# A windowed attention in a fused post-norm block: each unit's product with V one unit later than its scores, with eight exponentials per unit

### Which function is being tuned?

```python
def attn_layer(x, Wqkv, qs, ksc, Wo):      # 16 heads of 64
    q, k, v = split(x @ Wqkv)
    q, k = l2norm(q) * qs, l2norm(k) * ksc
    q, k = rotary(q), rotary(k)
    # windows of 32 tokens; each sees itself and the window before (64 keys)
    sim = einsum('bhwie,bhwje->bhwij', q, look(k)) * 8.0
    sim = where(mask, -finfo.max, sim)
    out = einsum('bhwij,bhwje->bhwie', softmax(sim, -1), look(v))
    return merge_heads(out) @ Wo
def ffn_layer(x, ...):
    a, gate = split(layernorm(x) @ W1 + b1)
    return a * gelu(gate) @ W2 + b2
for i in range(6):
    x = attn_layer(shift_tokens(x), ...) + x
    x = ffn_layer(shift_tokens(x), ...) + x
```

### Which lines change?

Turning the probabilities and the product with V move from unit n-2 to unit n-3 of a step. The turned probabilities go to bank KB instead of QK, at the head of TensorE's step, and are copied from there at the head of ScalarE's step. VectorE's subtraction of the maximum and its row sum are gone: the maximum is written negated, and ScalarE runs one exponential per head, straight from the bank of the scores, with the negated maximum as its bias and the row sum as an accumulated output. ScalarE's orders change too: the copy of the mask and that of vn now come before those of kT, oT and qT. The special order for the last unit of a sequence (`late`) is gone. Waits of each engine on what it reads and overwrites are part of the diff; blank lines are left out.

```diff
...
         qT = sb("qT", [P, HP, P])
         kT = sb("kT", [P, HP, 2, PAD + T])
         mx = sb("mx", [P, HH])
-        sm = sb("sm", [P, HH, 2 * WIN])
         pr = sb("pr", [P, HH, 2 * WIN])
         lsum = sb("lsum", [P, HH])
         rl = sb("rl", [P, HH])
...
             sem("tab_done"))
         kt_done, qt_done, kt_copied, qt_copied = sem("kt_done"), sem("qt_done"), sem("kt_copied"), sem("qt_copied")
         mask_done = sem("mask_done")
-        s_done, max_done, sub_done, exp_done = sem("s_done"), sem("max_done"), sem("sub_done"), sem("exp_done")
+        s_done, max_done, exp_done = sem("s_done"), sem("max_done"), sem("exp_done")
         sum_done, rl_done, pt_done, pt_copied, pv_done, o_done, ot_done, ot_copied, v_zeroed = (
             sem("sum_done"), sem("rl_done"), sem("pt_done"), sem("pt_copied"), sem("pv_done"), sem("o_done"), sem("ot_done"),
             sem("ot_copied"), sem("v_zeroed"))
...
             def step(n):
                 l, b, it, u, hf, j = unit_of(n)
                 m, m2, m3 = n - 1, n - 2, n - 3
-                late = u == 7 and n >= 2 * UNITS - 1
+                if 0 <= m3 < N:
+
+                    act.wait_ge(pt_done, m3 + 1)
+                    need(act, pv_done, m3)
+                    nc.scalar.activation(pT[:].rearrange("p h t -> p (h t)"), KB, ACT.Copy).then_inc(pt_copied, 1)
                 if n < N:
                     act.wait_ge(proj_done, n + 1)
...
                 ff(n, 0)
                 if 0 <= m2 < N:
-                    act.wait_ge(sub_done, m2 + 1)
+                    act.wait_ge(max_done, m2 + 1)
                     need(act, pt_done, m2)
-                    need(act, sum_done, m2)
-                    nc.scalar.activation(pr[:], sm[:], ACT.Exp).then_inc(exp_done, 1)
-                if 0 <= m3 < N:
-
-                    it3, hf3, j3 = m3 // UNITS, m3 % UNITS // NT, m3 % NT
-                    act.wait_ge(ot_done, m3 + 1)
-                    need(act, y_half, 2 * it3 - 1 + hf3)
-                    nc.scalar.activation(oT[:, hf3 * HP:(hf3 + 1) * HP, j3 * P:(j3 + 1) * P],
-                                         OB.rearrange("p (h t) -> p h t", t=P), ACT.Copy).then_inc(ot_copied, 1)
-                if 0 <= m2 < N and not late:
-                    probabilities(m2)
+                    need(act, rl_done, m2)
+                    for h in range(HH):
+                        last = nc.scalar.activation(pr[:, h, :], SB_[:, h * 2 * WIN:(h + 1) * 2 * WIN], ACT.Exp,
+                                                    bias=mx[:, h:h + 1], accum_out=lsum[:, h:h + 1])
+                    last.then_inc(exp_done, 1)
+                if 0 < m < N:
+
+                    act.wait_ge(exp_done, m)
+                    first = 0 if m % NT else 2 * WIN
+                    nc.scalar.activation(SB_.rearrange("p (h k) -> p h k", k=2 * WIN),
+                                         masks[:, first:first + 2 * WIN].unsqueeze(1).broadcast_to([P, HH, 2 * WIN]),
+                                         ACT.Copy).then_inc(mask_done, 1)
+                if n < N:
+
+                    act.wait_ge(v_done, n + 1)
+                    need(act, pv_done, n - 2)
+                    nc.scalar.activation(vn[:, n % 3].rearrange("p r h d -> p (r h d)"), VB, ACT.Copy).then_inc(v_copied, 1)
                 if 0 <= m < N:
                     mj = m % NT
...
                         rows = slice(64 * r, 64 * r + 64)
                         nc.scalar.activation(kT[rows, :, r, PAD + mj * P:PAD + (mj + 1) * P],
                                              KB[rows, :].rearrange("p (h t) -> p h t", t=P), ACT.Copy).then_inc(kt_copied, 1)
+                ff(n, 1)
+                if 0 <= m3 < N:
+
+                    it3, hf3, j3 = m3 // UNITS, m3 % UNITS // NT, m3 % NT
+                    act.wait_ge(ot_done, m3 + 1)
+                    need(act, y_half, 2 * it3 - 1 + hf3)
+                    nc.scalar.activation(oT[:, hf3 * HP:(hf3 + 1) * HP, j3 * P:(j3 + 1) * P],
+                                         OB.rearrange("p (h t) -> p h t", t=P), ACT.Copy).then_inc(ot_copied, 1)
+                if 0 <= m < N:
+
                     act.wait_ge(qt_done, m + 1)
                     nc.scalar.activation(qT[:].rearrange("p h t -> p (h t)"), QK[:, 1, :], ACT.Copy).then_inc(qt_copied, 1)
-                if 0 <= m2 < N and late:
-                    probabilities(m2)
-                ff(n, 1)
-                if 0 < m < N:
-
-                    act.wait_ge(sub_done, m)
-                    first = 0 if m % NT else 2 * WIN
-                    nc.scalar.activation(SB_.rearrange("p (h k) -> p h k", k=2 * WIN),
-                                         masks[:, first:first + 2 * WIN].unsqueeze(1).broadcast_to([P, HH, 2 * WIN]),
-                                         ACT.Copy).then_inc(mask_done, 1)
                 ff(n, 2)
-                if n < N:
-
-                    act.wait_ge(v_done, n + 1)
-                    need(act, pv_done, n - 2)
-                    nc.scalar.activation(vn[:, n % 3].rearrange("p r h d -> p (r h d)"), VB, ACT.Copy).then_inc(v_copied, 1)
-
-            def probabilities(m2):
-                act.wait_ge(pt_done, m2 + 1)
-                need(act, pv_done, m2)
-                nc.scalar.activation(pT[:].rearrange("p h t -> p (h t)"), QK[:, 0, :], ACT.Copy).then_inc(pt_copied, 1)
             def gelu(f, c, bank):
                 m = FCH[c]
...
             dve.wait_ge(zeroed, 10)
             dve.wait_ge(params_in, 16 * DEPTH * (3 + 2 * NF))
-            def sums(m2):
-                dve.wait_ge(exp_done, m2 + 1)
-                nc.vector.tensor_reduce(lsum[:], pr[:], AX.X, ALU.add).then_inc(sum_done, 1)
-                dve.wait_ge(sum_done, m2 + 1)
-                need(dve, o_done, m2)
-                nc.vector.reciprocal(rl[:], lsum[:]).then_inc(rl_done, 1)
-
             def step(n):
                 l, b, it, u, hf, j = unit_of(n)
-                m2 = n - 2
-                late = u == 7 and n >= 2 * UNITS - 1
+                m2, m3 = n - 2, n - 3
                 ff(n, 0)
                 if 0 <= m2 < N:
                     dve.wait_ge(s_done, m2 + 1)
+                    need(dve, exp_done, m2)
                     nc.vector.tensor_reduce(mx[:], SB_.rearrange("p (h k) -> p h k", k=2 * WIN), AX.X,
-                                            ALU.max).then_inc(max_done, 1)
-                    dve.wait_ge(max_done, m2 + 1)
-                    need(dve, exp_done, m2)
-                    nc.vector.tensor_tensor(sm[:], SB_.rearrange("p (h k) -> p h k", k=2 * WIN),
-                                            mx[:].unsqueeze(2).broadcast_to([P, HH, 2 * WIN]),
-                                            ALU.subtract).then_inc(sub_done, 1)
+                                            ALU.max, negate=True).then_inc(max_done, 1)
                 if n < N:
                     dve.wait_ge(sq_done, n + 1)
                     need(dve, clamp_done, n)
                     nc.vector.tensor_reduce(ss[:], sq, AX.X, ALU.add).then_inc(red_done, 1)
-                if 0 <= m2 < N and not late:
-                    sums(m2)
+                if 0 <= m3 < N:
+
+                    dve.wait_ge(pv_done, m3 + 1)
+                    dve.wait_ge(rl_done, m3 + 1)
+                    need(dve, ot_done, m3)
+                    nc.vector.tensor_tensor(on[:], OB.rearrange("p (h d) -> p h d", d=D),
+                                            rl[:].unsqueeze(2).broadcast_to([P, HH, D]), ALU.mult).then_inc(o_done, 1)
                 ff(n, 1)
                 if n < N:
...
                                             tab[:, l % 2, 2 * j, :].rearrange("p (a o d) -> p a o d", a=2, o=1)
                                             .broadcast_to([P, 2, HH, D]),
                                             ALU.mult).then_inc(cos_done, 1)
-                if 0 <= m2 < N and late:
-                    sums(m2)
-                if n < N:
-
                     dve.wait_ge(cos_done, n + 1)
                     dve.wait_ge(sin_done, n + 1)
                     nc.vector.tensor_tensor(qc.rearrange("p h (t f) -> p h t f", t=2),
...
                 ff(n, 2)
                 if 0 <= m2 < N:
-                    dve.wait_ge(pv_done, m2 + 1)
-                    dve.wait_ge(rl_done, m2 + 1)
-                    need(dve, ot_done, m2)
-                    nc.vector.tensor_tensor(on[:], OB.rearrange("p (h d) -> p h d", d=D),
-                                            rl[:].unsqueeze(2).broadcast_to([P, HH, D]), ALU.mult).then_inc(o_done, 1)
+                    dve.wait_ge(exp_done, m2 + 1)
+                    need(dve, o_done, m2)
+                    nc.vector.reciprocal(rl[:], lsum[:]).then_inc(rl_done, 1)
                 if n < N:
                     dve.wait_ge(rn_done, n + 1)
...
             def step(n):
                 l, b, it, u, hf, j = unit_of(n)
                 m, m2, m3 = n - 1, n - 2, n - 3
-                late = u == 7 and n >= 2 * UNITS - 1
```

(56 more changed lines are left out.)

### What does the profiler show before the change?

The page is one execution under the profiler, slowest core; times in us unless marked ns, Lnnn a source line. Parts: engine busy times, 40 slices in busy tenths (PEclk is TensorE's granted clock), DMA queues, the critical chain, the costliest instruction groups (busy, mean ns, idle before and its releaser), DMA issues.

```text
span 4367.7 us, 104611 instructions
## 1 busy us (share of the span) xinstructions
PE 3983.9 (91%) x38924; PEld 2262.2 (52%) x38924; DVE 3544.8 (81%) x4816; ACT 2926.6 (67%) x4793; POOL 2276.2 (52%) x1241
## 2 busy tenths in 40 slices
PE   6888769999999999999999999999999999999995
PEld 3444435555555555555555555555555555555553
DVE  5666668888888888888888888888888888888885
ACT  3445457777767777777777767777676777777773
POOL 1000056556556656565665665665565665556562
PEclk9999989999999999999999999999999999999997
DMA  2000012222222222222222222222222222222221
GB/s 61 6 2 5 0 35 57 53 55 55 68 63 54 56 54 55 74 57 56 55 53 62 68 58 53 56 54 70 64 55 54 55 54 74 56 55 55 54 54 36
DMA packets 282819, 224.92 MB, mean 51 GB/s; under 512 B 68342, under 2 KB 275828, under 8 KB 282356
## 3 DMA queue, kind: packets, MB, share of 16 engines
q1 hardware_dynamic: 282356, 218.70, 19.8%
HBM read 21.33 MB, written 2.10 MB: 5 GB/s over the span
## 4 chain that ended last, share of the span: by engine, by line
PE 62%; issue 20%; ACT 13%; DVE 2%; POOL 1%; SPq 1%; DMA 0%; ACTq 0%; POOLq 0%; DVEq 0%
PE banks L1081 14%; PE banks L902 13%; PE banks L1096 8%; PE banks L1160 8%; PE banks L1139 6%; PE banks L1111 5%; PE banks L1166 3%; ACT fg L583 2%; ACT kT L552 2%; ACT qT L555 1%; ACT L535 1%; ACT L583 1%; PE banks L1209 1%; PE banks L1213 1%; ACT pr L535 1%
## 5 line engine op out<-in xcount | busy, mean ns | idle before, releaser
L404 POOL TENSOR_TENSOR heads_qk<-heads_qk,tab 128x1024 f32<-128x1024 f32 x384 | 904.4, 2355 | 1222.0 <-ACT heads_qk L524 1221.9
L415 POOL TENSOR_TENSOR rn<-cl,neghalf 128x16 f32<-128x16 f32 x384 | 1177.1, 3065 | 32.0 <-POOL cl L412 0.2
L524 ACT ACTIVATE heads_qk<-banks 128x1024 f32<-128x1024 f32 x384 | 393.7, 1025 | 725.5 <-PE banks L1081 721.2
L1081 PE MATMUL banks<-wqkv,stream 128*128 128x512 f32 x1536 | 762.9, 620 | 8.0 <-ACT qT L555 6.2
L755 DVE TENSOR_REDUCE mx<-banks 128x8 f32<-128x512 f32 x384 | 265.0, 690 | 428.5 <-PE banks L1096 428.5
L1139 PE MATMUL banks<-qv,pT 128*32 128x128 f32 x6144 | 412.5, 276 | 91.8 <-ACT pT L576 91.8
L766 DVE TENSOR_REDUCE ss<-heads_qk 128x16 f32<-128x1024 f32 x384 | 464.5, 1210 | 33.6 <-ACT heads_qk L527 33.6
L803 DVE TENSOR_TENSOR qkr<-heads_qk,rn 128x1024 f32<-128x1024 f32 x384 | 477.8, 1244 | 5.6 <-POOL rn L415 5.6
L1096 PEld LDWEIGHTS banks<-kT,qT 128*32 128x32 f32 x12288 | 322.0, 112 | 307.8 <-issue 306.1
L786 DVE TENSOR_TENSOR heads_qk<-heads_qk 128x1024 f32<-128x1024 f32 x384 | 468.5, 1220 | 13.8 <-POOL heads_qk L404 2.3
L775 DVE TENSOR_TENSOR heads_qk<-heads_qk,tab 128x1024 f32<-128x1024 f32 x384 | 466.6, 1215 | 0.5 <-issue 0.5
(11 more groups left out here) (135 smaller groups left out, 6845.3 us busy)
## 6 DMA issues: line engine op xcount, KB each, us to landing
p_vwin<-vn SPq DMA_DIRECT2D x1536, 64.0 KB, 2.1
qv<-vn SPq DMA_DIRECT2D x768, 64.0 KB, 2.1
qv<-vn SPq DMA_DIRECT2D x1344, 32.0 KB, 1.9
wqkv<-in_L_ffn_Wqkv_dram SPq DMA_DIRECT2D x12, 768.0 KB, 5.1
wo<-in_L_ffn_Wo_dram SPq DMA_DIRECT2D x6, 512.0 KB, 4.3
xin<-in_L_attn_x_dram SPq DMA_DIRECT2D x8, 256.0 KB, 2.8
w<-in_L_ffn_W_dram SPq DMA_DIRECT2D x6, 341.0 KB, 3.6
out_dram<-y SPq DMA_DIRECT2D x4, 256.0 KB, 2.3
```

The lines of the kernel that those rows point to most:

```text
L404: pool.tensor_tensor(qs_.rearrange("p (a h) d -> p a h d", a=2), raw.rearrange("p (a h) d -> p a h d", a=2), tab[:, l % 2, 2 * j + 1, :].r ...
L415: pool.tensor_tensor(rn[:], cl[:], neghalf[:], ALU.pow).then_inc(rn_done, 1)
L1081: last = nc.tensor.matmul(QK[:, i, :], stream[:, batch(b, at, P)], wqkv[:, i * INNER + hf * 512:i * INNER + hf * 512 + 512], start=True, s ...
```

### How fast was the old version?

| | |
|---|---|
| time, median of three | 4376.83 us (4370.53 to 4377.12) |
| profiled execution: time, span | 4369.52 us, 4367.7 us |
| busy: TensorE, VectorE, ScalarE, GpSimd | 91%, 81%, 67%, 52% |
| chain that ended last, by engine | TensorE 62%, issue 20%, ScalarE 13%, VectorE 2% |
| second stage, from 1200 to 4200 us of the span | 311 units |
| VectorE L759 (subtraction) and L742 (row sum), each unit | 691 and 676 ns |
| ScalarE in a unit, mean: L535 exponential, L576 pT, L563 mask, L571 vn | 630, 597, 598, 591 ns |
| ScalarE in a unit: L552 kT (two), L541 oT | 585 ns each, 579 ns |
| ScalarE's waits in the unit shown below: before L535, before L576 | 0.55, 0.32 us |
| ScalarE's table loads, 47 before L535 and 48 before L583 | 1283 ns each |

### Did it help?

Slower: a run takes 9.7% more time than it did.

The changed kernel took 4804.19 us (4795.26 to 4805.94) against 4376.98 us (4370.53 to 4388.12) for the kernel before in the same rounds: a ratio of 1.0969, 95% interval 1.0943 to 1.0995. It is 427 us slower.

The account below looks back on a forecast made before the run. The prediction took ScalarE's closed loop through the projection as the new limit: 5.3 us plus 2.3 plus 2.6, then 0.4 for Gelu, 10.6 against 9.65 us, 384 times, is +365 us. It forecast 4,740 us, range 4,480 to 4,980.

Parts of the forecast that it names:

- a loop that would pass TensorE's 9.45 us a unit: ScalarE's copies, eight exponentials and the next projection into the same bank: predicted 10.2 us, becoming the limit in TensorE's place.
- The price of eight exponentials: On ScalarE, 64 elements each: 0.22 us after overlap plus an estimated 0.1 us for the accumulated sum, 2.6 us for eight.
- the loop is then 10.2 us: Second stage, ScalarE to projection and back: 7.6 us plus 2.6 us for the eight exponentials, against 9.45 us before.
- The copies and the rest of ScalarE, 5.3 us: ScalarE's 6.24 us without the exponential, the copy of pT and two waits, with the copies of mask and vn added.
- The wake of TensorE and the projection, 2.3 us: Loop's part on TensorE, from the end of qT's copy through the next projection (1.88 us): claimed to add 2.3 us.
- the Gelu steps add some 0.4 us on the mean: Gelu steps, now inside ScalarE's loop, lengthen the mean unit by some 0.4 us, from 10.2 to 10.6 us.
- 10.6 us a unit: Predicted mean unit of the second stage after the change, against 9.65 us before; 384 times, that gives +365 us.
- the stalls of every eighth unit: Loads of the Gelu and Exp tables (1.283 us each) hold up copies, making the mean unit 9.65 us instead of 9.45.
- the other side: Sums free, exponentials overlapping to 0.15 us each, TensorE still the limit, stalls shrinking: about 4,310 us; chance of faster 0.10.

### Why was the prediction right, and where its steps were off?

**The main cause.** The kernel became 427 us slower (4376.98 to 4804.19 us) because eight exponentials with bias and accumulated sum take 2.52 us of ScalarE in every unit (128 tokens, 8 heads) where one took 0.63, and stand in a closed loop: projection, ScalarE's copies up to that of the turned queries, next projection into the same bank. Putting one exponential (with VectorE's subtraction and row sum) back into the changed kernel, and nothing else, gave 4272.57 us (4375.69 for the kernel before in those rounds): the exponentials cost 532 us, and the rest of the change gains 103 us.

**The loop, right in kind.** The prediction was 4,740 us (4,480 to 4,980), from a loop that would pass TensorE's 9.45 us a unit. After the change ScalarE holds 48% of the chain of waits, TensorE 20%, and TensorE stands idle before the projection until ScalarE's copy of the turned queries (qT) ends. Moving ScalarE's copies of mask and vn back behind that copy, with the eight exponentials kept, took 333 us off (4471.51 us): it is the length of this loop that counts, not ScalarE's busy share of 76%.

**The price of eight exponentials, right.** 0.22 us each plus an estimated 0.1 us for the sum made 2.6 us; the trace has 2.52. The sum is an instruction of its own behind each exponential, 232 ns long and partly overlapped. With VectorE summing the rows instead, the eight took 1.78 us, so it costs 0.09 us each; and that kernel took 4452.22 us, so leaving the accumulated output off gave back 352 of the 532 us. The Trainium skill, "ScalarE: Activation LUTs", section What ACT_TABLE_LOAD costs, gives an instruction with a bias from a tile as about 280 ns plus 0.833 ns an element, which for 64 elements is an estimate of 333 ns, and an overlap of about 93 ns between neighbours; the trace agrees on the duration, with 338 ns each. From start to start, the page's figures give an estimate of 240 ns; without the accumulated output the trace has 1.78/8 = 0.22 us.

**The plain unit, too long.** The step "the loop is then 10.2 us" measured 9.79 in a unit in which ScalarE has no extra work, and each of its three terms was a little long. The copies and the rest of ScalarE, 5.3 us, took 5.14, for the copies of mask and vn add 1.01 us and not 1.19: neighbouring copies overlap by about 0.1 us, and I had added their durations. The wake of TensorE and the projection, 2.3 us, took 2.13; the rows that the prediction names show only the 1.88 of the projection. The eight exponentials, 2.6 us, took 2.52.

**The special units, too short.** The step "the Gelu steps add some 0.4 us on the mean" had no rows behind its size. Eight units in a row after the change took 85.92 us, 10.74 on the mean and 0.95 above the plain one. The two units with Gelus and table loads make 0.55 of that (13.36 and 10.60 us). The rest, 0.40, the prediction had not counted: a unit with the square for the layer norm took 12.24 us, and one in which the output projection waits for ScalarE's copy of oT took 10.54. Before the change, too, the longest of eight units (10.28 us) was the one with the square, and it has no table load. In the changed order the square stands ahead of the copy of qT, and TensorE waited 104.1 us for it over the run; with one exponential in that same order it waited 52.3 us, and 50.1 before the change. So it is the eight exponentials that lengthen this wait, and not the place of the square: the loop has no slack left to hide the extra work.

**The clock, a term that the prediction did not have.** In the units with the third Gelu and with the square, TensorE was idle for 2.50 and 2.03 us; the granted clock behind that was 0.63 and 0.65, some of the projection ran at 1.2 GHz, and it took 3.53 and 3.02 us instead of the 1.95 of a plain unit. Over the run the projection's matmuls took 102 us more than before the change, a part of it from the clock. No run took this part away by itself; it is read from the two traces. That 10.6 us a unit was predicted and 10.74 measured is in part luck: a plain unit too long and special units too short nearly cancelled.

**What the rest of the change can give, wrong.** The prediction said that taking the waits for probabilities out of TensorE's order gives back at most the stalls of every eighth unit. With one exponential the plain unit itself fell from 9.45 to 8.98 us, 0.47 less, and the kernel to 4272.57 us. About 0.29 us of that stands where the product with V and the scores, both on tiles of 32 columns, now follow each other. The other 0.18 is in the turns, and goes with a wait in the plain units that the prediction overlooked: before the change, the load of weights for the turn of the probabilities started 0.11 us behind the end of the exponential. This split is read from two traces; no run made it. TensorE's 9.45 us was not a floor set by its work, but by its order. The time that the prediction gave the other side, 4,310 us, lies near those 4272.57, but by another way: it wanted the sums free and the eight exponentials faster.

### What carries over to other kernels?

Before work is moved from a busy engine to an idle one, find the closed loop through the idle engine (here: bank, projection, copies, bank) and add its durations up; ScalarE, idle for 33% of the span, had only about 1.1 us a unit to give (9.45 us less 6.24 from ScalarE's first copy of the projection to the end of that of qT, less 2.13 for the wake and the projection, as measured after the change). One exponential over 512 elements took 0.63 us, eight over 64 elements each took 1.78, and with an accumulated output, which adds an instruction to each, 2.52. In an in-order loop, put the copy that the next step waits for ahead of those that nobody waits for: two copies behind it instead of ahead of it were worth 333 us here.

### What did the runs show of the hardware that I had not expected?

- ScalarE's accumulated output shows as a row of its own, ACTIVATION_READ_ACCUMULATOR, 232 ns, of which 0.09 us each time was left after overlap.
- TensorE's granted clock fell to 0.63 and 0.65 in the stretch after 2.50 and 2.03 us without work; matmuls of 592 ns then took up to 1193 ns. There the idle time came with a second cost, a slower projection behind it. It does not follow from the length of the wait alone: after 1.96 us without work in the kernel before, the granted clock was 1.00; and with the accumulated output left off, a wait of 1.6 us was followed by a projection of 1.88 us in one sequence and of 3.49 us in the next.
- Two groups of matmuls on small tiles that stand together took 1.88 us where they took 2.02 us apart, and four turns behind such a group took 0.59 us where four elsewhere took 0.44.
